# A hand-ordered macaron block (FP4 feed-forward, attention, FP4 feed-forward) on five engines: the order of each engine's program is laid out anew

## The chip, the core and the metric

The kernel runs on one core of a Trainium2 chip. The metric is the device time of one launch in microseconds (us), from runs of the same kernel on the same inputs. A profile is one further execution, seen by the hardware profiler. Engines are named as in the profile: PE (TensorE), DVE (VectorE), ACT (ScalarE), POOL (GpSimd), SP (SyncE, which here only issues transfers).

## The reference

The input x holds 32 sequences of 512 tokens of 256 values, in float32. The result is

```
x = x + 0.5 * ffn(layernorm(x))
x = x + attention(layernorm(x))
x = x + 0.5 * ffn(layernorm(x))

ffn(x):       q(h) @ q(w_down).T   with h = silu(q(x) @ q(w_gate).T) * (q(x) @ q(w_up).T)
q(v):         blocks of 16 values: scale = max(|v|) / 6, v / scale rounded to the FP4 grid, times scale
attention(x): q = x Wq.T + bq, k = x Wk.T + bk, p = softmax(q k.T / 16)
              (I + p - mean(p)) @ x
```

The hidden width of the feed-forward part is 704.

## The kernel before, in words

**Tiles and programs.** A sequence is 4 tiles of 128 tokens. Five kinds of work exist. A *tile* (256 of them) is one feed-forward pass of 128 tokens: gate and up products into `gu_ps`, silu, product `hid`, block maxima, quantization, transposition of the result `h_dq` into `hT`, down product, addition to x. A *front* (64) is layer norm and quantization of a whole sequence ahead of a feed-forward part; its result `f_dq` is transposed into `xT`. An *afront* (32) is the layer norm ahead of attention: `a_xs`, split into float16 parts `xs_hi` and `xs_lo`, both transposed into `aT`, then two projections into `tr_a` (called project), their copies `qT`, `qT_hi`, `qT_lo`, and the small column `rho`. A *query* (64) is attention for 256 tokens: scores into `sc_ps`, maximum, exponential, weights `prob`, their float16 parts `p16`, transposition into `pT`, and two weighted sums (called attend).

**Slots.** `schedule()` lays a list of slots, 8 to an iteration; the iteration `it` runs from -1 to 34. Each slot j = 0 to 7 starts a tile: in slots 0 to 3 one of the first feed-forward part of sequence `it`, in slots 4 to 7 one of the second part of sequence `it - 2`. Queries of sequence `it - 1` start in slots 0 and 2, fronts in slots 0 (second part, sequence `it - 2`) and 4 (first part, sequence `it + 1`), the afront of sequence `it` in slot 6. In a slot, `s.tile[k]` is the tile that was started k slots before (its age), and so with `s.query[k]`, `s.front[k]` and `s.afront[k]`. The four tiles that a front prepares start 4 slots after it.

**Order.** Nothing is planned on the chip. `walk()` makes each of the five engines run its own `emit(s, pair)` for one slot after the other (28 of the iterations in a hardware loop over pairs). Each engine works strictly in the order in which its `emit` is written, and waits on semaphores for what other engines must have done. The ages are each engine's own: POOL multiplies `h_xq` for `s.tile[2]` while ACT and DVE use its result for `s.tile[1]`, so POOL's program lies one slot behind theirs in numbering, and not in time.

The order inside a slot, before:

- SP (L504 to L545): load of x (j = 0), store (j = 3), `xT` of front[2] (L529), first half of query[3]'s `pT` (L501), `aT` from `xs_hi` of afront[2] (L491), `hT` of tile[1] (L542), `aT` from `xs_lo` of afront[2] (L491), second half of query[3]'s `pT`.
- POOL (L556 to L640): `xs_lo` of afront[3] (L563), `f_xn` of front[2] (L575), `f_xq` of front[3] (L582), `a_ve` and `a_rstd` of afront[2] (L588, L590), `h_xq` of tile[2] (L597; the profile calls h_xq, hid, sg and h_t all `tile_area`), `a_xs` (L607), all of query[4]: `s_one`, `s_scale`, `s_nmean`, two `prob` (L626), two low halves of `p16` (L633); `f_ve`, `f_rstd` of front[1].
- ACT (L682 to L818): row sums of afront[1] (L689) and of front[0] (L706), `xs_hi` (L717), `qT` 0 and `qT_hi` 0 of afront[3] (L723, L726), second exponential of query[3] (L732), squares of afront[1] (L741), silu of tile[0] (L748), `qT` 1 and `qT_hi` 1 (L754, L757), `rho`, squares of front[0] (L772), the four of tile[1] (`h_unit`, `h_sigma`, `h_sh`, `h_y` L790), high halves of `p16` of query[3] (L798), `f_sh` and `f_y` of front[1] (L809), first exponential of query[2] (L816).
- DVE (L858 to L1004): `qT_lo` 0 (L862), `f_s` (L866), maxima of query[2] (L870), first attend's addition of query[4] (L876), bias, `f_t` (L896), `f_rs` (L903), `f_q` (L907), `f_sl`, the two `f_dq` (L915, L918), `hid` of tile[0] (L926), `qT_lo` 1 (L931), addition of tile[3] (L941), block maxima (L947, L952), `h_t` of tile[1] (L956), `h_s` (L963), `h_sl` (L968), `h_q` (L972), two `h_dq` (L977, L980), `h_rs` of tile[0] (L987), `f_am` of front[0] (L991), `s_rsum` of query[2] (L998), second attend's addition (L1004).
- PE (L1107 to L1181): gate/up parts 0 and 1 of tile[0], project 0 and rho of afront[3], first attend of query[4], gate/up part 2, project 1, down product of tile[3] (L1158), second attend, scores of query[1]. All other products have line L1085, that of the helper `products`.

`gu_ps` is held once, so gate/up part 1 of a tile waits for `hid` of the tile before.

## Time and profile before

| | us |
|---|---|
| median of 3 runs | 2983.21 |
| lowest, highest | 2982.44, 2983.3 |
| the profiled execution | 2980.94 |
| its span, first to last instruction | 2979.1 |

The span is divided by engine into busy and idle time. For idle time the profile names what ended it, as inferred from semaphores. The products on PE are pipelined, so that a duration is longer than the distance between two starts; for PE the distances in the timeline are read.

### The profile page before, as it was taken

Reading aid. Unit: us, or ns where it says so; the run is one execution under the profiler, and the core shown is the slowest. Engines: PE = TensorE matmul, PEld = TensorE weight load, DVE = VectorE, ACT = ScalarE, POOL = GpSimd, SP = SyncE. Lnnn points to the kernel's source line nnn. Section 1 sums busy time; section 2 is a strip of 40 time slices with the busy share of each in tenths; the row PEclk is TensorE's granted clock in tenths of the full one; section 3 lists DMA queues with packets and bytes.
Section 4 is the critical chain, followed back from the end, with each engine's and each line's share of the span. In section 5 each row is a group of like instructions: output and inputs, shape, how many; then the busy total and the mean of one; then the engine's idle time right before and its main releaser. Section 6 shows DMA issues by size and latency. Waiting matters only on the chain.

```text
span 2979.1 us, 44836 instructions
## 1 busy us (share of the span) xinstructions
PE 2164.5 (73%) x12746; PEld 1228.4 (41%) x12746; DVE 2199.0 (74%) x3833; ACT 1491.9 (50%) x3771; POOL 1318.4 (44%) x1399
## 2 busy tenths in 40 slices
PE   2667777777787777787777787777777777777766
PEld 1334444444444444444434444434444444444433
DVE  5567877787777787787777787777787778787755
ACT  2455555544555554554554454555555555555442
POOL 3245534445535444544444544443544544453432
PEclk9889989898888998898898898988899889898877
DMA  2233433333433333433333433343343343343332
GB/s 58 46 62 71 81 74 69 81 75 68 85 70 71 79 77 68 87 68 75 77 74 69 85 78 71 71 84 66 77 82 69 73 81 69 74 86 69 68 58 55
DMA packets 741699, 216.03 MB, mean 73 GB/s; under 512 B 706465, under 2 KB 741153, under 8 KB 741409
## 3 DMA queue, kind: packets, MB, share of 16 engines
q1 hardware_dynamic: 741408, 212.54, 35.3%
q8 instruction: 136, 2.23, 0.3%
q14 instruction: 155, 1.26, 0.1%
HBM read 19.53 MB, written 16.78 MB: 12 GB/s over the span
## 4 chain that ended last, share of the span: by engine, by line
DVE 32%; PE 20%; issue 17%; POOL 8%; DMA 7%; ACT 6%; SPq 2%; DVEq 1%; POOLq 0%; ACTq 0%
PE gu_ps L1085 6%; PE out_ps L1158 5%; DVE h_q L972 4%; PE tr_a L1085 4%; DMA pT<-p 4%; PE out_ps L1085 4%; DVE tile_area L956 4%; DVE h_am L947 3%; DMA aT<-xs_lo 3%; POOL tile_area L597 3%; DVE f_t L896 3%; DVE tile_area L926 2%; DVE h_sl L968 2%; DVE x_later L941 2%; POOL a_xs L607 2%
## 5 line engine op out<-in xcount | busy, mean ns | idle before, releaser
L1085 PE MATMUL gu_ps<-wgu_hi,xT 128*128 128x512 f16 (+1 forms) x3072 | 980.5, 382 | 137.7 <-DVE tile_area L926 45.0
L597 POOL TENSOR_TENSOR tile_area<-tile_area,h_rs 128x704 f32<-128x704 f32 x256 | 355.1, 1387 | 917.6 <-DVE h_rs L987 598.6
L1085 PE MATMUL gu_ps<-wgu_lo,xT 128*128 128x512 f16 (+1 forms) x1536 | 587.5, 382 | 0.0
L1085 PEld LDWEIGHTS gu_ps<-wgu_hi,xT 128*128 128x128 f16 x3072 | 317.2, 103 | 493.2 <-issue 103.0
L1085 PE MATMUL out_ps<-xs_hi,pT 128*128 128x256 f16 x1024 | 239.2, 319 | 318.8 <-DMA pT<-p 303.0
L1158 PE MATMUL out_ps<-wd_hi,hT 128*128 128x256 f16 x1536 | 363.5, 280 | 21.8 <-DMA hT<-h_dq 21.8
L1158 PE MATMUL out_ps<-wd_lo,hT 128*128 128x256 f16 (+1 forms) x1536 | 376.7, 280 | 0.0
L748 ACT ACTIVATE tile_area<-gu_ps,gu_unit 128x704 f32<-128x704 f32 x256 | 215.1, 840 | 286.7 <-PE gu_ps L1085 286.5
L926 DVE SCALAR_TENSOR_TENSOR tile_area<-gu_ps,gu_unit,tile_area 128x704 f32<-128x704 f32 x256 | 237.0, 926 | 141.8 <-PE gu_ps L1085 90.0
L1085 PE MATMUL tr_a<-aT,m_hi 128*128 128x512 f16 x256 | 105.0, 503 | 269.3 <-DMA aT<-xs_lo 269.2
L956 DVE SCALAR_TENSOR_TENSOR tile_area<-h_y,tile_area 128x704 f32<-128x704 bf16 x256 | 245.8, 960 | 44.2 <-ACT h_y L790 42.7
L790 ACT ACTIVATE h_y<-tile_area 128x704 bf16<-128x704 f32 x256 | 201.3, 786 | 153.5 <-POOL tile_area L597 153.3
L1085 PEld LDWEIGHTS out_ps<-xs_hi,pT 128*128 128x128 f16 x1024 | 114.3, 112 | 382.3 <-issue 331.6
L582 POOL TENSOR_TENSOR f_xq<-f_xn,f_rs 128x1024 f32<-128x1024 f32 x64 | 123.5, 1930 | 253.5 <-DVE f_rs L903 253.5
L972 DVE SCALAR_TENSOR_TENSOR h_q<-h_y,tile_area 128x704 f16<-128x704 bf16 x256 | 228.6, 893 | 0.0
L947 DVE TENSOR_REDUCE h_am<-tile_area 128x44 f32<-128x704 f32 x256 | 224.5, 877 | 0.4
L1085 PEld LDWEIGHTS gu_ps<-wgu_lo,xT 128*128 128x128 f16 x1536 | 158.2, 103 | 146.7 <-issue 20.4
L723 ACT ACTIVATE qT<-tr_a,c_col 128x512 f32<-128x512 f32 x32 | 22.0, 688 | 346.5 <-PE tr_a L1085 346.5
L1158 PEld LDWEIGHTS out_ps<-wd_lo,hT 128*128 128x128 f16 (+1 forms) x1536 | 152.8, 99 | 89.4 <-issue 59.5
L1158 PE MATMUL out_ps<-wd_late,hT 128*128 128x256 f16 x1280 | 187.3, 278 | 0.0
L633 POOL TENSOR_TENSOR p<-prob,p 128x512 f16<-128x512 f32 x128 | 182.0, 1443 | 0.5 <-ACT p L798 0.5
L1158 PEld LDWEIGHTS out_ps<-wd_hi,hT 128*128 128x128 f16 x1536 | 154.8, 101 | 63.2 <-DMA hT<-h_dq 24.8
(146 smaller groups left out, 4472.5 us busy)
## 6 DMA issues: line engine op xcount, KB each, us to landing
x<-in_L_attn_x SPq DMA_DIRECT2D x32, 512.0 KB, 4.5
out<-x_later SPq DMA_DIRECT2D x32, 512.0 KB, 3.1
hT<-h_dq SPq DMA_TRANSPOSE x256, 3.1
pT<-p SPq DMA_TRANSPOSE x128, 3.1
xT<-f_dq SPq DMA_TRANSPOSE x64, 4.3
w_raw<-in_L_ffn_w_down SPq DMA_DIRECT2D x1, 704.0 KB, 7.6
w_raw<-in_L_ffn_w_gate SPq DMA_DIRECT2D x1, 640.0 KB, 4.6
w_raw<-in_L_ffn_w_up SPq DMA_DIRECT2D x1, 640.0 KB, 5.8
```

The costliest lines, as they stand in the source:

```text
L582: g.tensor_tensor(blocks(f_xq[:, :], XB), blocks(f_xn[:, :], XB), per_block(f_rs[:, :], XB), ALU.mult).then_inc(f_xq_done.sem, 1)
L597: g.tensor_tensor(blocks(h_xq[:, n % 2, :], FB), blocks(hid[:, n % 2, :], FB), per_block(h_rs[:, n % 2, 0:FB], FB), ALU.mult).then_inc(xq_ ...
L633: g.tensor_tensor(p16[:, i, 1, :], prob[:, i, :], p16[:, i, 0, :], ALU.subtract).then_inc(p_lo_done.sem, 1)
L748: a_.activation(sg[:, n % 2, :], gu_ps[:, 0:FF], ACT.Silu, scale=gu_unit[:, :]).then_inc(silu_done.sem, 1)
L790: a_.activation(h_y[:, n % 2, :], h_xq[:, n % 2, :], ACT.Abs, scale=LIFT).then_inc(lifted.sem, 1)
L896: v.scalar_tensor_tensor(out=f_t[:, :], in0=f_y[:, :], scalar=ROUND_MIN, in1=f_xq[:, :], op0=ALU.max, op1=ALU.add).then_inc(f_t_done.sem, 1)
L926: v.scalar_tensor_tensor(out=hid[:, n % 2, :], in0=gu_ps[:, FF:GU], scalar=gu_unit[:, :], in1=sg[:, n % 2, :], op0=ALU.mult, op1=ALU.mult) ...
L947: v.tensor_reduce(h_am[:, n % 2, 0:FB], blocks(hid[:, n % 2, :], FB), AX.X, ALU.max, apply_absolute_value=True).then_inc(am_done.sem, 1)
L956: v.scalar_tensor_tensor(out=h_t[:, n % 2, :], in0=h_y[:, n % 2, :], scalar=ROUND_MIN, in1=h_xq[:, n % 2, :], op0=ALU.max, op1=ALU.add).th ...
L972: v.scalar_tensor_tensor(out=h_q[:, n % 2, :], in0=h_y[:, n % 2, :], scalar=ROUND_MIN, in1=h_t[:, n % 2, :], op0=ALU.max, op1=ALU.subtract ...
L1085: ins = t_.matmul(dst, x, y, start=(i == 0), stop=(i == len(todo) - 1))
L1158: ins = t_.matmul(out_bank(turn_down[n]), h, w, start=(i == 0), stop=(i == len(terms) - 1))
```

## The change

The slots stay, and what starts in them. The number of ages goes from 5 to 8, and the order and the ages in all five `emit` functions are written anew. Work that changes its age, or is cut:

| operation | before | after |
|---|---|---|
| PE scores of a query | query[1], last in the slot, one signal | query[2], first in the slot, one signal for each half |
| PE attends | query[4]; the second behind the down product | query[5]; both ahead of the down product |
| PE project 0 and 1, rho | afront[3], rho behind project 0 | afront[3], rho behind project 1 |
| DVE maxima of the scores | query[2], start of the slot | query[1], behind the block maxima |
| DVE h_q and both h_dq | tile[1], behind h_t | tile[2]: h_q first in the slot, h_dq behind hid |
| DVE f_am | front[0], near the end | front[1], second in the slot |
| DVE second f_dq | front[2], ahead of hid | front[2], last but one in the slot |
| ACT exponentials | 0: query[2] last; 1: query[3] | both query[3], h_sh and h_y between them |
| ACT f_y | front[1] | front[3], ahead of the exponential and h_y |
| ACT sums, means, squares of both norms | four tiles together, one mean | two and two, a mean (`f_nm`, `a_nm`) for each half; the sums of an afront's first two tiles already in afront[0] |
| POOL h_xq | tile[2], front and afront work ahead of it | tile[3], near the start of the slot |
| POOL norm of an afront | afront[2], xs_lo afront[3] | all afront[3] |
| POOL a query's weights | query[4] | s_one, s_scale query[4]; the rest query[5] |
| SP hT | tile[1], between the two aT | tile[0], behind pT, aT and xT |
| SP pT, aT, xT | query[3], afront[2], front[2] | query[2], afront[0], front[1] |

The new orders, by engine:

- SP: pT 0 of query[2], load of x, aT from xs_hi, pT 1, aT from xs_lo, xT, hT, store.
- POOL: s_nmean, h_xq, a_ve, prob 0, a_rstd, prob 1, f_ve, low half 0, a_xs, low half 1, f_rstd, f_xq of front[3], f_xn tiles 0 and 1, xs_lo, s_one, f_xn tiles 2 and 3, s_scale.
- ACT: squares 2, 3 of afront[2]; f sums 0, 1; h_sigma; f_y; rho of afront[4]; f_nm first half; exponential 0; high half 1 of query[4]; a_nm first half; f sums 2, 3; h_sh and h_y of tile[2]; f_sh; qT 0; xs_hi; exponential 1; silu of tile[0]; qT_hi 0; a sums 2, 3 of afront[1]; f_nm second half; qT 1; a_nm second half; a squares 0, 1; f squares 0, 1; a sums 0, 1 of afront[0]; f squares 2, 3; high half 0 of query[3]; h_unit of tile[1]; qT_hi 1.
- DVE: h_q of tile[2]; f_am; first attend's addition; bias; hid; f_t; both qT_lo; f_s; first h_dq; second attend's addition; f_rs; second h_dq; block maxima of tile[0]; f_q, f_sl, first f_dq of front[2]; addition of tile[3]; h_am's last reduction; maxima of query[1]; h_sl; h_s; h_t of tile[1]; s_rsum; second f_dq; h_rs.
- PE: scores of query[2]; gate/up 0, 1; attend 0 of query[5]; project 0; gate/up 2; attend 1; project 1 and rho; down product of tile[3].

Cuts from the diff:

```diff
-OUT_TURNS = (("att0", "query", 4), ("down", "tile", 3), ("att1", "query", 4))
-AGES = 5
+OUT_TURNS = (("att0", "query", 5), ("att1", "query", 5), ("down", "tile", 3))
+AGES = 8
...
             def emit(s, pair):
+                if s.query[2] is not None:
+                    turn_probs(s.query[2], 0, pair)
...
+                if s.afront[0] is not None:
+                    turn_tokens(s.afront[0], 0, pair)
+                if s.query[2] is not None:
+                    turn_probs(s.query[2], 1, pair)
+                if s.afront[0] is not None:
+                    turn_tokens(s.afront[0], 1, pair)
+                if s.front[1] is not None:
+                    f = s.front[1]
                     sp.wait_ge(f_dl_done.sem, f_dl_done.at(f + 1, pair))
...
-                if s.query[3] is not None:
-                    turn_probs(s.query[3], 0, pair)
-                if s.afront[2] is not None:
-                    turn_tokens(s.afront[2], 0, pair)
-                if s.tile[1] is not None:
-                    n = s.tile[1]
+                if s.tile[0] is not None:
+                    n = s.tile[0]
                     sp.wait_ge(dl_done.sem, dl_done.at(n + 1, pair))
...
                     sp.dma_start_transpose(hT[:, n % 2, :, :], h_dq[:, n % 2, :]).then_inc(hT_in[n % 2].sem, 16)
-                if s.afront[2] is not None:
-                    turn_tokens(s.afront[2], 1, pair)
-                if s.query[3] is not None:
-                    turn_probs(s.query[3], 1, pair)
...
                 if s.front[0] is not None:
                     f = s.front[0]
+                    act.wait_ge(f_sum_done.sem, f_sum_done.at(TILES * f + 2, pair))
                     if pair is not None or f >= 1:
                         act.wait_ge(f_xn_done.sem, f_xn_done.at(TILES * f, pair))
-                    a_.activation(f_nm[:, :], f_sum[:, :], ACT.Copy, scale=-1.0 / D).then_inc(f_nm_done.sem, 1)
+                    a_.activation(f_nm[:, 0:2], f_sum[:, 0:2], ACT.Copy, scale=-1.0 / D).then_inc(f_nm_done.sem, 1)
...
             def emit(s, pair):
+                if s.tile[2] is not None:
+                    n = s.tile[2]
+                    dve.wait_ge(t_done.sem, t_done.at(n + 1, pair))
+                    v.scalar_tensor_tensor(out=h_q[:, n % 2, :], in0=h_y[:, n % 2, :], scalar=ROUND_MIN,
+                                           in1=h_t[:, n % 2, :], op0=ALU.max, op1=ALU.subtract).then_inc(q_done.sem, 1)
...
+            def scores(half, i):
+
+                tok = slice((2 * half + i) * P, (2 * half + i + 1) * P)
+                return products(sc_ps[:, i, :].rearrange("p (t k) -> p t k", k=P),
+                                [(qT_hi[:, c, tok], qT_lo[:, c, tok], aT[:, 0, :, c, :], aT[:, 1, :, c, :]) for c in range(DC)])
...
             def emit(s, pair):
+                if s.query[2] is not None:
+                    a = s.query[2]
+                    seq, half = a // QPS, a % QPS
+                    if half == 0:
+                        pe.wait_ge(ql_done.sem, ql_done.at(DC * (seq + 1), pair))
+                        pe.wait_ge(rho_done.sem, rho_done.at(seq + 1, pair))
+                    if pair is not None or a >= 1:
+                        pe.wait_ge(exp_done.sem, exp_done.at(2 * a - 1, pair))
+                    scores(half, 0).then_inc(score_full.sem, 1)
+                    if pair is not None or a >= 1:
+                        pe.wait_ge(exp_done.sem, exp_done.at(2 * a, pair))
+                    scores(half, 1).then_inc(score_full.sem, 1)
```

## Rows read from the trace of the kernel before

**Rows 1.** The page: busy time of the engines.
```profile
PE 2164.5 (73%) x12746; PEld 1228.4 (41%) x12746; DVE 2199.0 (74%) x3833; ACT 1491.9 (50%) x3771; POOL 1318.4 (44%) x1399
```

**Rows 2.** The tile of the input: its load in slot 0, count, durations, first and last.
```profile
L512 SPq DMA_DIRECT2D x<-in_L_attn_x x31: 392/411/1142, 68.6 to 2671.8; - x31
```

**Rows 3.** Windows: length, busy us of each engine (x instructions), PEclk, DMA share, GB/s.
```profile
1549.89:1555.44 5.55, 4.55 (x30) 2.86 (x31) 5.48 (x13) 2.46 (x4) 0.00 (x0) 1.00 0.50 96
...
68.60:2671.80 2603.20, 1940.33 (x11493) 1100.14 (x11494) 1959.75 (x3419) 1346.05 (x3428) 1183.07 (x1253) 0.89 0.37 74
```

**Rows 4.** Waits: who for whom, us in total, times, longest.
```profile
PE out_ps L1085 <- DMA pT<-p: 303.0, 90, 8.2
...
PE tr_a L1085 <- DMA aT<-xs_lo: 269.2, 32, 14.8
...
PE gu_ps L1085 <- DMA xT<-f_dq: 43.9, 5, 16.5
```

**Rows 5.** Timeline of SP: start, duration, one iteration's transfer issues.
```profile
1519.69 1.25 SPq L491 DMA_TRANSPOSE aT<-xs_hi  x1
1526.65 1.36 SPq L542 DMA_TRANSPOSE hT<-h_dq  x1
1528.19 1.23 SPq L491 DMA_TRANSPOSE aT<-xs_lo  x1
```

**Rows 6.** Timeline of PE around the wait for aT.
```profile
1531.43 1.03 PE L1085 MATMUL tr_a<-aT,m_hi 128*128 128x512 f16 x2 [7.41 <-DMA aT<-xs_lo]
```

**Rows 7.** The page: transfers from issue to landing, median us.
```profile
pT<-p SPq DMA_TRANSPOSE x128, 3.1
xT<-f_dq SPq DMA_TRANSPOSE x64, 4.3
```

**Rows 8.** Windows of PE after an idle stretch: length, PE busy, PEclk.
```profile
1504.89:1507.02 2.13, 2.13 (x6) 0.50 1.23 193
1507.02:1511.78 4.76, 4.76 (x31) 0.99 0.43 95
```

**Rows 9.** Timeline of POOL.
```profile
1511.44 2.17 POOL L607 TENSOR_SCALAR a_xs<-x_later,a_nm,a_rstd 128x256 f32<-128x256 f32 x4
1517.71 2.12 POOL L563 TENSOR_TENSOR xs_lo<-a_xs,xs_hi 128x1024 f16<-128x1024 f32 x1 [4.10 <-ACT xs_hi L717]
...
1523.14 4.16 POOL L575 TENSOR_SCALAR f_xn<-x_later,f_nm,f_rstd 128x256 f32<-128x256 f32 x4 [0.33 <-POOL f_rstd L640]
...
1555.59 1.39 POOL L597 TENSOR_TENSOR tile_area<-tile_area,h_rs 128x704 f32<-128x704 f32 x1 [9.75 <-DVE s_rsum L998]
...
1583.15 1.93 POOL L582 TENSOR_TENSOR f_xq<-f_xn,f_rs 128x1024 f32<-128x1024 f32 x1
```

**Rows 10.** Timeline of DVE.
```profile
1555.07 0.43 DVE L987 RECIPROCAL h_rs<-h_s 128x45 f32<-128x45 f32 x1
...
1555.44 0.93 DVE L926 SCALAR_TENSOR_TENSOR tile_area<-gu_ps,gu_unit,tile_area 128x704 f32<-128x704 f32 x1
...
1582.10 1.13 DVE L963 TENSOR_SCALAR h_s<-h_am 128x45 f32<-128x45 f32 x1
1583.15 2.03 DVE L968 SCALAR_TENSOR_TENSOR h_sl<-h_s,h_unit,h_sh 128x88 f16<-128x88 f32 x1
```

**Rows 11.** DVE groups: count, busy us and mean ns, idle before.
```profile
L968 DVE SCALAR_TENSOR_TENSOR h_sl<-h_s,h_unit,h_sh 128x88 f16<-128x88 f32 x256 | 134.4, 525 | 0.0
...
L963 DVE TENSOR_SCALAR h_s<-h_am 128x45 f32<-128x45 f32 x256 | 91.3, 357 | 0.2
```

**Rows 12.** Timeline of ACT: an exponential with its table load, h_y, loop branch, f_y.
```profile
1514.44 0.42 ACT L706 ACTIVATE f_scrap<-x_later 128x256 f16<-128x256 f32 x1 [2.16 <-issue]
...
1547.30 1.28 ACT L816 ACT_TABLE_LOAD   x1
1548.59 0.78 ACT L816 ACTIVATE expo<-sc_ps,s_bias,score_unit 128x512 f32<-128x512 f32 x1
...
1585.11 1.06 ACT L809 ACTIVATE f_y<-f_xq 128x1024 bf16<-128x1024 f32 x1 [4.64 <-POOL f_xq L582]
```

More of the change, by code:

```diff
@@ L557, in emit @@
             def emit(s, pair):
+                if s.query[5] is not None:
+                    a = s.query[5]
+                    pool.wait_ge(one_done.sem, one_done.at(a + 1, pair))
+                    pool.sem_inc(pool_passed.sem, 1)
+                    g.tensor_scalar(s_nmean[:, :], s_one[:, :], 1.0, -SP / TOKENS, ALU.add, ALU.mult).then_inc(nmean_done.sem, 1)
+                if s.tile[3] is not None:
+                    n = s.tile[3]
+                    pool.wait_ge(rs_done.sem, rs_done.at(n + 1, pair))
+                    if pair is not None or n >= 2:
+                        pool.wait_ge(t_done.sem, t_done.at(n - 1, pair))
+                    g.tensor_tensor(blocks(h_xq[:, n % 2, :], FB), blocks(hid[:, n % 2, :], FB),
+                                    per_block(h_rs[:, n % 2, 0:FB], FB), ALU.mult).then_inc(xq_done.sem, 1)
@@ L564, in emit @@
+                if s.front[3] is not None:
+                    f = s.front[3]
+                    pool.wait_ge(f_rs_done.sem, f_rs_done.at(f + 1, pair))
+                    if pair is not None or f >= 1:
+                        pool.wait_ge(f_t_done.sem, f_t_done.at(f, pair))
+                    g.tensor_tensor(blocks(f_xq[:, :], XB), blocks(f_xn[:, :], XB),
+                                    per_block(f_rs[:, :], XB), ALU.mult).then_inc(f_xq_done.sem, 1)
                 if s.front[2] is not None:
@@ L643, in _ @@
+                if s.query[4] is not None:
+                    g.tensor_scalar(s_scale[:, :], s_rsum[:, :], SP, 0.0, ALU.mult, ALU.add).then_inc(scale_done.sem, 1)
             for m in range(2):
@@ new lines, in emit @@
+                if s.tile[2] is not None:
+                    n = s.tile[2]
+                    act.wait_ge(unit_done.sem, unit_done.at(n + 1, pair))
+                    a_.activation(h_sh[:, n % 2, :, :], twice(h_s[:, n % 2, 0:FB], FB), ACT.Copy,
+                                  scale=h_unit[:, n % 2:n % 2 + 1]).then_inc(sh_done.sem, 1)
+                    act.wait_ge(xq_done.sem, xq_done.at(n + 1, pair))
+                    if pair is not None or n >= 2:
+                        act.wait_ge(q_done.sem, q_done.at(n - 1, pair))
+                    a_.activation(h_y[:, n % 2, :], h_xq[:, n % 2, :], ACT.Abs, scale=LIFT).then_inc(lifted.sem, 1)
@@ L773, in emit @@
                                       accum_out=f_ss[:, t:t + 1]).then_inc(f_ss_done.sem, 1)
+                if s.afront[0] is not None:
+                    b = s.afront[0]
+                    last = [n for n, x in enumerate(info["tile"]) if x == (1, b, 1)][0]
+                    act.wait_ge(out_added.sem, out_added.at(turn_down[last] + 1, pair))
+                    if pair is not None or b >= 1:
+                        act.wait_ge(a_nm_done.sem, a_nm_done.at(2 * b - 1, pair))
+                    for t in (0, 1):
+                        a_.activation(a_scrap1[:, t, :], x1[:, b % 2, t, :], ACT.Copy, accum_out=a_sum[:, t:t + 1]).then_inc(a_sum_done.sem, 1)
@@ L903, in emit @@
                     v.reciprocal(f_rs[:, :], f_s[:, :]).then_inc(f_rs_done.sem, 1)
+                if s.tile[2] is not None:
+                    n = s.tile[2]
+                    dve.wait_ge(sl_done.sem, sl_done.at(n + 1, pair))
+                    v.tensor_tensor(pairs(h_dq[:, n % 2, FF:2 * FF]), pairs(h_q[:, n % 2, :]),
+                                    per_pair(h_sl[:, n % 2, :, :], FB), ALU.mult).then_inc(dl_done.sem, 1)
+                if s.tile[0] is not None:
+                    n = s.tile[0]
+                    dve.wait_ge(hid_done.sem, hid_done.at(n + 1, pair))
+                    v.tensor_reduce(h_am[:, n % 2, 0:FB], blocks(hid[:, n % 2, :], FB), AX.X, ALU.max,
+                                    apply_absolute_value=True).then_inc(am_done.sem, 1)
                 if s.front[2] is not None:
@@ new lines, in emit @@
+                    v.scalar_tensor_tensor(out=h_t[:, n % 2, :], in0=h_y[:, n % 2, :], scalar=ROUND_MIN,
+                                           in1=h_xq[:, n % 2, :], op0=ALU.max, op1=ALU.add).then_inc(t_done.sem, 1)
+                if s.query[2] is not None:
+                    a = s.query[2]
+                    dve.wait_ge(exp_done.sem, exp_done.at(2 * a + 2, pair))
+                    if pair is not None or a >= 1:
+                        dve.wait_ge(prob_done.sem, prob_done.at(2 * a, pair))
+                    v.reciprocal(s_rsum[:, :], s_sum[:, :]).then_inc(rsum_done.sem, 1)
@@ L982, in emit @@
+                if s.front[2] is not None:
+                    f = s.front[2]
+                    dve.wait_ge(f_sl_done.sem, f_sl_done.at(f + 1, pair))
+                    v.tensor_tensor(pairs(f_dq[:, 1, :]), pairs(f_q[:, :]),
+                                    per_pair(f_sl[:, :, :], XB), ALU.mult).then_inc(f_dl_done.sem, 1)
                 if s.tile[0] is not None:
```

535 lines of the change are left out of this document (279 added, 256 removed).

## Prediction

> **What bounds the kernel now.** Start with the shares [rows 1]: the busiest engines, DVE and PE, work 74% and 73% of the span. No engine is full. The load of x in slot 0 gives the length of an iteration [rows 2]: 30 iterations between its first and last issue, (2671.8 - 68.6) / 30 = 86.8 us. In that stretch DVE is busy 1959.75 us, POOL 1183.07 [rows 3], that is 65.3 and 39.4 us per iteration; DVE idles 21.5. One slot with nothing but tile work and no wait takes 5.55 us, of which DVE is busy 5.48 [rows 3]. Eight such slots are 44 us; the rest of the 65.3 is fronts, queries and the afront.
>
> Where do 21.5 us go? The waits name transfers [rows 4]: the attends wait 303.0 us for pT, the projections 269.2 for aT, per iteration 9.5 and 8.4, and only then does `gu_ps` proceed, on which DVE depends. The timeline of SP shows that the aT wait is no transfer at work [rows 5]: the issue of hT stands between the two halves of aT. `xs_lo` ended at 17.71 + 2.12 = 1519.83 [rows 9], its transfer was issued at 1528.19, 8.4 us later, behind hT at 1526.65, and hT needed h_dq at the end of DVE's slot. PE then sat idle 7.41 us [rows 6]. [...] So what bounds the kernel is not an engine but waits in in-order queues, with DVE's 65.3 us as the floor below them.
>
> **The change part by part.** I follow DVE's new order through the eight slots, with durations from the old rows, and look at each wait for whether its producer is in time. Numbers in this part that have no row are read off the distances of starts in the same timelines, and are estimates.
>
> *Removed.* aT: on SP both halves now stand ahead of hT, so 8.4 us of queueing go. The chain from the addition of an afront's last tile is then: two sums, mean and four squares 3.0; variance and root 1.3; `a_xs` 2.17 and `xs_lo` 2.12 [rows 9]; `xs_hi` 1.1; transfer 3.1 + 0.1; some seven hops of 0.1: 13.6 us. DVE's own work between that addition and the projection is 12 to 14 us (rest of slot 6, slots 7 and 0, start of slot 1). The wait is nearly covered, and what is late next there is `f_am`, below. pT: the attends move one slot later. From `s_rsum` the chain is 0.6 for the small operations, `h_xq` 1.4, two `prob` 1.8, one low half 1.45, transfer 3.2: 8.5 us, against some 11 us until PE gets to attend 0 (rest of two slots, gate/up, scores). Both waits [rows 4] should shrink to near nothing. They cost DVE most of its 21.5 idle us.
>
> *Left or new*, in us per iteration:
>
> (a) xT comes later. The second `f_dq` moves from before hid to the end of slots 2 and 6. Its transfer takes 4.3 [rows 7], then gate/up 0 to 2 of the next tile but one. [...] From slot 2 PE has the scores to do meanwhile: 1.0. Together 3.5.
>
> (b) `f_am` is second in DVE's slot 1 and hid stands behind it. Chain from gate/up 1 in slot 0: silu 0.85, mean 0.2, squares 2.0, variance and root 1.6, `f_xn` between 2.2 and 4.16 [rows 9], I take 3.0 because half of it lies beside DVE work: 7.7 us, against 6.5 of other work. With hops, 1.9.
>
> (c) Table load and exponential 0 now stand ahead of h_y: 1.28 + 0.78 and the accumulator's read [rows 12]. In slot 4 this makes `h_t` 1.3 late; in slot 2 DVE has `f_t` and `f_q` to do, 0.
>
> (d) `f_y` (1.06 [rows 12]) for the front of slot 4 comes behind `f_xq` 1.93 [rows 9], and that behind two `prob` and two low halves: DVE wants `f_t` about 1.2 before it is there.
>
> (e) Branch at the end of the hardware loop: 2.16 once in two iterations [rows 12], hidden now in part, 1.1 then.
>
> (f) Small gaps between DVE instructions: 0.07 in 5.55 [rows 3], 0.8.
>
> Sum (a) to (f): 9.8.
>
> (g) Collisions of DVE and POOL. POOL and certain DVE operations do not run together [rows 9, 10]: `h_s`, 45 values long, took 1.13 and ended with POOL's low half; `h_sl`, mean 0.525 [rows 11], took 2.03 and ended when `f_xq` did (1583.15 + 1.93 = 1585.08). Four `f_xn` took 4.16 beside `h_t`, `h_q` and `h_dq`. Operations that read `gu_ps`, and reductions, pass freely: hid at 1555.44 kept 0.93 beside `h_xq` at 1555.59. Before, hid follows h_rs, and `h_xq` (1.39) runs beside it. Now `h_q` follows h_rs. It is issued 0.1 before POOL hears of h_rs, holds POOL for 0.8, then `h_xq` runs until 2.2 after h_rs, and `h_dq` or `f_t`, due at 1.6, wait 0.55. In slots 1 and 5 `f_am` fills this; in six slots it costs 3.0 together (bounds: 0, and 8 x 1.39 = 11 if POOL goes first). [...]
>
> (h) Halves: three more small ACT operations of 0.2 per iteration. ACT is busy 1346.05 / 30 = 44.9 us [rows 3] and has room: 0. No matrix product is added, nor a transfer.
>
> Sum: 65.3 + 3.0 + 9.8 = 78.1, taken as 78.0 us per iteration instead of 86.8. 32 iterations are worth 282 us. The 200 us outside (setup, fill, drain) I leave as they are; one slot more of depth there is 5 us either way. The profiled execution took 2980.94, 2.3 below the median: 2983.2 - 282 = 2701, I say 2700.
>
> **The rivals.** *Forecast, 2610 to 2790:* the long queueing goes and is replaced by several waits of 1 to 3 us. For it: the sum. Chance 0.48.
>
> *DVE is the bound.* Buffers absorb (a) to (d) and only (e) to (g) stay: 65.3 + 3.0 + 1.9 = 70.2 us, 16.6 saved, 2452. For it: DVE work is the same and each chain misses by little; with less pausing PE's mean clock of 0.89 [rows 3] rises. Against: PE and DVE are tied tile by tile through `gu_ps`. Range 2440 to 2610, chance 0.19.
>
> *Waits grow back.* xT twice and aT once arrive a few us later than in my sum, because POOL, held by DVE, lengthens all three chains: +5 us, 83 us, 2861; 2790 to 2977. [...] Chance 0.22.
>
> *Slower, by collisions.* Before, POOL's long operations ran mostly while DVE stood idle. Now they lie near the slot's middle, beside `h_sl`, `h_s`, `h_t`. A tile hit as there [rows 10] loses 1.13 + 2.03 - 0.357 - 0.525 = 2.3 us beyond the means [rows 11]. In all eight slots this is 18 us, 96 per iteration, 3290 us. The change breaks even if the gain of 8.8 is eaten, so at 1.1 us per slot: four of eight tiles hit. For it: POOL has front, query or afront work in nearly all slots. Against: POOL's total is the same, and blocks DVE only for what is left of an operation. Chance of slower 0.08.
>
> *The change leaves the time alone*: another queue holds hT or aT back just as long. SP's single order would have to bring the same 8 us. Chance 0.03.
>
> **How the numbers follow.** 2700 is the likeliest case. The range leaves out the best part of the DVE case (about 0.08), and the slower end (0.11): 2480 to 2890. Faster by over 0.2% (about 6 us, roughly what runs of this kernel can tell): 0.48 + 0.19 + 0.22 = 0.89. Same 0.03, slower 0.08.
>
> **What would show it.** Loads of x 78 us apart. The wait of tr_a for aT below 3 us each, not 8.4; attends' wait for pT near 0; SP issues aT from xs_lo within 1 us of its end. The wait of gu_ps for xT up from 43.9 us in all to some 100 to 200. DVE waits for f_xn, for h_y and for f_y appear. `h_dq` L977 or `h_xq` longer on average than before, h_sl and h_s about as before; PE's mean clock above 0.89. I am wrong if hid waits for gu_ps as long as before, if h_sl and h_s average over 1 us, or if hT is what PE waits for.

## The result, and the profile after

The changed kernel took 2518.8 us, median of 4 runs (2513.7 to 2520.7), the kernel before 2983.3 beside it: a ratio of 0.844, 95% interval 0.842 to 0.845, or 464 us saved. The profiled execution took 2513.7, its span is 2511.9. Predicted were 2700, range 2480 to 2890.

The changed kernel's page: the engines' busy time (against [rows 1]).
```profile
PE 2054.3 (82%) x12746; PEld 1175.6 (47%) x12746; DVE 2171.5 (86%) x3833; ACT 1489.3 (59%) x3867; POOL 1424.8 (57%) x1399
```
DVE is busy for 27.5 us less than before, PE for 110 less (its mean granted clock rose from 0.89 to 0.97), POOL for 106 more. The same work is packed into less time.

The load of x in slot 0, and the window between its first and last issue, against [rows 2] and [rows 3]; columns as there.
```profile
L513 SPq DMA_DIRECT2D x<-in_L_attn_x x31: 389/392/998, 66.1 to 2268.0; - x31
...
66.10:2268.00 2201.90, 1850.19 (x11575) 1057.14 (x11576) 1943.58 (x3439) 1351.53 (x3537) 1285.29 (x1262) 0.97 0.44 88
```
An iteration takes 2201.9 / 30 = 73.4 us (before 86.8). DVE works 1943.6 / 30 = 64.8 of them (65.3) and idles 8.6 (21.5); POOL works 42.8 (39.4). Of the 467 us between the two profiled executions 30 x 13.4 = 401 lie in this window, 63 behind the last load (244 us of span instead of 307), 3 ahead of the first.

What DVE waited for inside this window, in the kernel before (us in total, times, longest).
```profile
DVE qT_lo L862 <- ACT qT_hi L726: 190.2, 28, 7.6
DVE x_later L876 <- PE out_ps L1085: 153.7, 31, 9.1
DVE tile_area L926 <- PE gu_ps L1085: 69.6, 45, 11.3
...
DVE tile_area L956 <- ACT h_y L790: 35.5, 42, 1.4
...
DVE f_am L991 <- POOL f_xn L575: 25.3, 28, 3.1
```
And in the changed kernel, the same view.
```profile
DVE f_am L960 <- POOL f_xn L663: 76.4, 59, 3.0
DVE tile_area L985 <- PE gu_ps L1177: 55.7, 15, 11.0
DVE tile_area L985 <- ACT tile_area L827: 33.9, 14, 2.9
DVE h_q L955 <- issue: 24.5, 13, 2.1
DVE h_sl L1066 <- ACT h_sh L789: 23.1, 13, 1.9
DVE s_nmax L1062 <- PE sc_ps L1177: 22.2, 45, 3.5
DVE f_t L990 <- ACT f_y L738: 4.6, 2, 2.5
DVE x_later L1052 <- PE out_ps L1273: 3.9, 4, 1.3
DVE tile_area L1079 <- ACT h_y L794: 3.8, 14, 0.4
```
`qT_lo` needs the query, which needs aT; `x_later` L876 needs the attends, which need pT. These two, 344 of the 643 us that DVE idled in this window, are gone. So are most of the waits for `h_y` (35.5 to 3.8) and for the down product (43.8 to 3.9). The wait for `f_xn` has grown (25.3 to 76.4), those for `h_sh` (23.1) and for the scores (22.2) are new, and no wait that is left comes near the two that went. The whole span's waits for transfers say the same (against [rows 4]); pT, 303.0 before, is not in the list any more.
```profile
PE out_ps L1273 <- DMA hT<-h_dq: 138.8, 75, 3.5
...
PE gu_ps L1177 <- DMA xT<-f_dq: 103.0, 43, 17.3
...
PE tr_a L1177 <- DMA aT<-xs_lo: 14.1, 17, 3.4
```
The waits for hT are PE's, 1.9 us each, and they have grown: before they were 21.8 us in all. DVE's list shows 3.9 us for the down products that depend on them, so DVE hardly felt them.

SP's timeline where an afront's tokens are turned, against [rows 5], and POOL's at the same place.
```profile
1221.42 1.23 SPq L491 DMA_TRANSPOSE aT<-xs_lo  x1
1223.50 1.37 SPq L537 DMA_TRANSPOSE hT<-h_dq  x1
```
```profile
1219.13 2.13 POOL L649 TENSOR_TENSOR xs_lo<-a_xs,xs_hi 128x1024 f16<-128x1024 f32 x1 [1.33 <-ACT xs_hi L814]
```
`xs_lo` ends at 1221.26, its transfer is issued 0.16 us later; before, 8.4. Over all 32 sequences the median is 0.16 us, before 7.5.

DVE's groups whose mean changed most, before (busy us, mean ns of one, idle before).
```profile
L977 DVE TENSOR_TENSOR h_dq<-h_q,h_sh 128x704 f16<-128x704 f16 x256 | 147.9, 578 | 20.1
L884 DVE SCALAR_TENSOR_TENSOR s_mneg<-s_nmax,score_unit,rho 128x2 f32<-128x2 f32 x64 | 15.9, 248 | 3.7
```
And after, with `h_s` and `h_sl` of [rows 11].
```profile
L1007 DVE TENSOR_TENSOR h_dq<-h_q,h_sh 128x704 f16<-128x704 f16 x256 | 169.0, 660 | 0.2
L1066 DVE SCALAR_TENSOR_TENSOR h_sl<-h_s,h_unit,h_sh 128x88 f16<-128x88 f32 x256 | 131.8, 515 | 23.1 <-ACT h_sh L789 23.1
...
L973 DVE SCALAR_TENSOR_TENSOR s_mneg<-s_nmax,score_unit,rho 128x2 f32<-128x2 f32 x64 | 83.5, 1305 | 0.1
L1074 DVE TENSOR_SCALAR h_s<-h_am 128x45 f32<-128x45 f32 x256 | 62.7, 245 | 0.2
```
An operation with the same operands as before and another mean has met POOL more often, or less: that is my reading of the means, and pair by pair the trace agrees where it matters. `s_mneg` lay beside POOL's `h_xq` 62 of 64 times, and the long `h_s` of the kernel before beside `prob` or the low halves of `p16` 62 of 63 times. `s_mneg` takes 67.6 us more, the two `h_dq` 36 (21 in the one shown); `h_s` gives 29 back, and `h_t`, `f_t` and `h_q` 18, 22 and 5. That is 104 us of new collisions for 74 of old ones. Summed over all its instructions, DVE's durations grew by 32 us.

DVE's busy time fell by 27.5 us all the same, because it counts a stretch once in which two neighbouring instructions overlap, and they overlap for 59 us more. The small second reduction of `h_am` is the clearest case. Before, it stood directly behind the large one whose result it reads, and began after that had ended; now the addition of tile[3] stands between them, and it begins 0.08 us before its neighbour ends. That alone takes 23 us off DVE's busy time.

POOL paid too: `h_xq` takes 72.3 us more in all, and `s_one` and `s_nmean`, two values each, 46.

### The profile page after: what moved, and what is told of

It reads as the page before. It is cut to its first block and busy times, and to the rows that moved or that the text cites. A ratio compares the mean times of both kernels' runs of the same rounds, so it can differ in the third digit from the quotient of the medians.

```text
span 2511.9 us, 45362 instructions
## 1 busy us (share of the span) xinstructions
PE 2054.3 (82%) x12746; PEld 1175.6 (47%) x12746; DVE 2171.5 (86%) x3833; ACT 1489.3 (59%) x3867; POOL 1424.8 (57%) x1399
## 5 line engine op out<-in xcount | busy, mean ns | idle before, releaser
L1177 PE MATMUL gu_ps<-wgu_hi,xT 128*128 128x512 f16 (+1 forms) x3072 | 942.5, 371 | 125.0 <-DMA xT<-f_dq 103.0
L567 POOL TENSOR_TENSOR tile_area<-tile_area,h_rs 128x704 f32<-128x704 f32 x256 | 427.4, 1669 | 471.3 <-DVE h_rs L1097 471.3
L1177 PE MATMUL gu_ps<-wgu_lo,xT 128*128 128x512 f16 (+1 forms) x1536 | 569.0, 370 | 0.0
L1273 PE MATMUL out_ps<-wd_hi,hT 128*128 128x256 f16 x1536 | 370.4, 283 | 232.6 <-DMA hT<-h_dq 138.8
L1177 PEld LDWEIGHTS gu_ps<-wgu_hi,xT 128*128 128x128 f16 x3072 | 306.2, 100 | 463.3 <-issue 150.1
L955 DVE SCALAR_TENSOR_TENSOR h_q<-h_y,tile_area 128x704 f16<-128x704 bf16 x256 | 223.4, 873 | 24.6 <-issue 24.5
L1079 DVE SCALAR_TENSOR_TENSOR tile_area<-h_y,tile_area 128x704 f32<-128x704 bf16 x256 | 227.5, 888 | 4.7 <-ACT h_y L794 4.6
L657 POOL TENSOR_TENSOR s_one<-s_sum,s_rsum 128x2 f32<-128x2 f32 x64 | 37.8, 590 | 318.1 <-DVE s_rsum L1086 318.1
L1177 PE MATMUL out_ps<-xs_hi,pT 128*128 128x256 f16 x1024 | 189.0, 273 | 17.5 <-DVE x_later L1052 17.1
L1177 PE MATMUL sc_ps<-aT,qT_hi 128*128 128x512 f16 x512 | 161.1, 398 | 23.9 <-DVE qT_lo L997 23.7
L1024 DVE TENSOR_TENSOR h_dq<-h_q,h_sl 128x704 f16<-128x704 f16 x256 | 176.1, 688 | 0.0
L1007 DVE TENSOR_TENSOR h_dq<-h_q,h_sh 128x704 f16<-128x704 f16 x256 | 169.0, 660 | 0.2
```

Source lines behind the costliest of these rows:

```text
L567: g.tensor_tensor(blocks(h_xq[:, n % 2, :], FB), blocks(hid[:, n % 2, :], FB), per_block(h_rs[:, n % 2, 0:FB], FB), ALU.mult).then_inc(xq_ ...
L955: v.scalar_tensor_tensor(out=h_q[:, n % 2, :], in0=h_y[:, n % 2, :], scalar=ROUND_MIN, in1=h_t[:, n % 2, :], op0=ALU.max, op1=ALU.subtract ...
L1007: v.tensor_tensor(pairs(h_dq[:, n % 2, 0:FF]), pairs(h_q[:, n % 2, :]), per_pair(h_sh[:, n % 2, :, :], FB), ALU.mult).then_inc(dh_done.sem, 1)
L1024: v.tensor_tensor(pairs(h_dq[:, n % 2, FF:2 * FF]), pairs(h_q[:, n % 2, :]), per_pair(h_sl[:, n % 2, :, :], FB), ALU.mult).then_inc(dl_don ...
L1079: v.scalar_tensor_tensor(out=h_t[:, n % 2, :], in0=h_y[:, n % 2, :], scalar=ROUND_MIN, in1=h_xq[:, n % 2, :], op0=ALU.max, op1=ALU.add).th ...
L1177: ins = t_.matmul(dst, x, y, start=(i == 0), stop=(i == len(todo) - 1))
```

## The experiments

For each kernel one number is worked out the same way: the length of an iteration (loads of x), and DVE's busy and idle part in it. Ratios are to the kernel before, measured beside each.

| kernel | us, median | ratio, 95% | iteration | DVE busy | idle |
|---|---|---|---|---|---|
| before | 2983.3 | 1 | 86.8 | 65.3 | 21.5 |
| a1_sp_order | 2825.8 | 0.949 (0.945 to 0.952) | 82.0 | 65.6 | 16.4 |
| a2_attend_later | 2902.6 | 0.973 (0.971 to 0.975) | 84.5 | 66.1 | 18.4 |
| a3_both | 2670.9 | 0.895 (0.894 to 0.897) | 77.6 | 66.9 | 10.6 |
| after | 2518.8 | 0.844 (0.842 to 0.845) | 73.4 | 64.8 | 8.6 |
| b1_ht_between | 2957.5 | 0.991 (0.990 to 0.993) | 87.4 | 64.2 | 23.2 |
| c1_at_lo_behind_ht | 2638.3 | 0.884 (0.882 to 0.885) | 77.5 | 64.8 | 12.6 |
| c2_xt_behind_ht | 2855.5 | 0.956 (0.955 to 0.958) | 84.1 | 63.8 | 20.3 |
| b3_fdq_early | 2551.6 | 0.855 (0.854 to 0.856) | 74.6 | 65.8 | 8.9 |
| b6_xshi_behind_silu | 2581.7 | 0.865 (0.864 to 0.866) | 75.3 | 66.2 | 9.1 |
| b5_extra_reduce | 2595.8 | 0.869 (0.868 to 0.870) | 75.8 | 69.6 | 6.2 |
| b78_norms_scores_whole | 2519.6 | 0.843 (0.842 to 0.844) | 73.4 | 64.9 | 8.6 |
| d1_mneg_first | 2508.1 | 0.840 (0.839 to 0.841) | 73.1 | 64.8 | 8.4 |
| best_b6_d1 | 2563.6 | 0.858 (0.856 to 0.860) | 75.4 | 66.2 | 9.2 |

**The two waits, one at a time, in the kernel before.** a1 moves one transfer on SP:
```diff
                     turn_tokens(s.afront[2], 0, pair)
+                if s.afront[2] is not None:
+                    turn_tokens(s.afront[2], 1, pair)
                 if s.tile[1] is not None:
...
                     sp.dma_start_transpose(hT[:, n % 2, :, :], h_dq[:, n % 2, :]).then_inc(hT_in[n % 2].sem, 16)
-                if s.afront[2] is not None:
-                    turn_tokens(s.afront[2], 1, pair)
```


> The kernel before, with one edit: on SP the transfer of aT from xs_lo stands directly behind that from xs_hi, ahead of hT. Queue theory (the 8.4 us between the end of xs_lo and its issue are on the path of every iteration): the wait of tr_a for aT falls from 8.4 to under 2 us per iteration, f_am and hT become late next, 5 to 7 us per iteration are gained, 2760 to 2830 us. Rival, joint order (only the new order of all five engines together brings anything, since each removed wait is replaced at once by the next): under 2 us per iteration, 2920 to 2983 us.

a2 moves attends and their additions one slot on, twice on PE and twice on DVE (the last four lines stand for all four):
```diff
-OUT_TURNS = (("att0", "query", 4), ("down", "tile", 3), ("att1", "query", 4))
-AGES = 5
+OUT_TURNS = (("att0", "query", 5), ("down", "tile", 3), ("att1", "query", 5))
+AGES = 6
...
-                if s.query[4] is not None:
-                    a = s.query[4]
+                if s.query[5] is not None:
+                    a = s.query[5]
```


> The kernel before, with one edit: both attends on PE and their additions on DVE belong to query[5] instead of query[4], one slot later; the weights and pT are made when they were. Queue theory: the attends' wait for pT (9.5 us per iteration) falls to near 0, about 5 us per iteration are gained because DVE idles less than PE waits, 2790 to 2860 us. Joint-order rival: 2920 to 2983 us.

a3 is both.

> The kernel before with both edits (aT halves together on SP, attends one slot later). Queue theory: the two gains add, 10 to 12 us per iteration out of the 13.4 of the whole change, 2600 to 2665 us; the rest of the new order is worth 100 us or less. Joint-order rival: 2850 us or more, the rest of the order is worth 300 us.

The wait for aT, first in a1, then in a3:
```profile
PE tr_a L1085 <- DMA aT<-xs_lo: 131.0, 32, 11.3
```
```profile
POOL xs_lo L563 <- ACT xs_hi L717: 205.9, 32, 7.8
...
DVE tile_area L926 <- ACT tile_area L748: 117.2, 29, 7.7
...
PE tr_a L1085 <- DMA aT<-xs_lo: 51.0, 32, 11.3
```
a1 halves the wait for aT (from 269.2) and saves 159 us, as the queue theory had it, though 4.1 us of wait per iteration are left and not under 2; pT stays at 294.8. a2 ends the wait for pT (1.2 us are left) and saves 82. That is 2902.6 us, between the ranges of the queue theory and of its rival, because ACT becomes late. The list of a3 shows it, and a2's has the same two lines (210.4 and 117.1): POOL waits for ACT's `xs_hi` (69.9 us before), and hid for ACT's silu (24.8 before). Together they save 314 of the 464 us, more than 159 + 82 = 241: in a3 the wait for aT is 51.0, and not the 131.0 of a1, so each alone leaves part of its gain in the other's wait. a3 missed the queue theory's 2600 to 2665 us by 6, and the rest of the new order is worth more than the 100 us that I had allowed it, 152 us: 4.2 per iteration, of which the table gives half to DVE's idle time (10.6 to 8.6) and half to its busy time (66.9 to 64.8).

**The order on SP, undone in the changed kernel.** b1 puts hT between the halves of aT as before; since it then also stands ahead of xT, its edit moves two things. c1 and c2 do one each: c1 has only the half of aT from `xs_lo` behind hT.
```diff
-                if s.afront[0] is not None:
-                    turn_tokens(s.afront[0], 1, pair)
...
                     sp.dma_start_transpose(hT[:, n % 2, :, :], h_dq[:, n % 2, :]).then_inc(hT_in[n % 2].sem, 16)
+                if s.afront[0] is not None:
+                    turn_tokens(s.afront[0], 1, pair)
```
c2 leaves both halves of aT in front, and has hT ahead of xT.
```diff
                     turn_tokens(s.afront[0], 1, pair)
+                if s.tile[0] is not None:
...
+                    sp.dma_start_transpose(hT[:, n % 2, :, :], h_dq[:, n % 2, :]).then_inc(hT_in[n % 2].sem, 16)
                 if s.front[1] is not None:
...
-                if s.tile[0] is not None:
...
-                    sp.dma_start_transpose(hT[:, n % 2, :, :], h_dq[:, n % 2, :]).then_inc(hT_in[n % 2].sem, 16)
```


> The changed kernel, with one undo: on SP hT stands again between the two halves of aT. Queue theory: in slot 6 xs_lo must wait for h_dq of the tile; in the trace of the changed kernel h_dq ends 2 us after xs_lo could be issued, plus 1.4 us for the issue, so aT lands 3.5 us later and 2 to 4 us per iteration are lost, 2580 to 2650 us. Rival (the SP order does not matter any more once the other programs are shifted): 2515 to 2530 us.

> The changed kernel; on SP only the transfer of aT from xs_lo moves behind hT (xT keeps its place ahead of hT). The run with hT between the halves of aT had also put xT behind hT, and its waits name xT (460 us) before aT (119 us). Theory aT (the place of aT carries its loss): 2800 us or more. Theory xT (the place of xT carries it): aT lands some 3.5 us later, 2 to 4 us per iteration, 2580 to 2650 us.

> The changed kernel; on SP only xT moves behind hT of the same slot. hT there waits for h_dq of the slot after, 2.7 to 3.5 us later than f_dq, and its issue takes 1.4. Theory xT: twice per iteration xT is 4 to 5 us later, PE idles 6 us and then runs at its lower clock, 8 to 12 us per iteration, 2780 to 2900 us. Theory aT: under 2 us per iteration, 2530 to 2580 us.

The wait for aT in c1 (14.1 in the changed kernel), then the waits of c2:
```profile
PE tr_a L1177 <- DMA aT<-xs_lo: 106.1, 30, 5.5
```
```profile
DVE tile_area L985 <- PE gu_ps L1177: 406.9, 68, 10.9
PE gu_ps L1177 <- DMA xT<-f_dq: 377.6, 64, 17.2
```
b1 fell far outside what was expected, because its edit moved more than I had reckoned. c1 and c2 part the two: half of aT behind hT costs 119 us, xT behind hT 337; together 456, about b1's 439. Each lies in the range of the theory that the loss is mainly xT's. With hT ahead of both, next to nothing of the change's gain is left (ratio 0.991), though the other four programs are those of the changed kernel. The larger of the two is one that I had not priced: in c2 xT waits until the tile's `h_dq` is done, PE stands idle meanwhile, and hid then waits 407 us for `gu_ps`.

PE's timeline in c2 at such a place (in brackets, the idle time before and what ended it):
```profile
1203.30 0.61 PE L1177 MATMUL gu_ps<-wgu_hi,xT 128*128 128x512 f16 x1 [6.09 <-DMA xT<-f_dq]
```
The clock granted to PE over the next 2.13 us was 0.50 there, and 0.50 to 0.67 after all 48 waits for xT of 4.6 to 6.5 us in c2.

In the changed kernel the same wait is 1.77 in one iteration and some 3.1 in the next, below.

**The new small waits.** b3 takes the one for xT away, by putting the second `f_dq` right behind the first on DVE:
```diff
                                     per_pair(f_sh[:, :, :], XB), ALU.mult).then_inc(f_dh_done.sem, 1)
+                if s.front[2] is not None:
+                    f = s.front[2]
+                    dve.wait_ge(f_sl_done.sem, f_sl_done.at(f + 1, pair))
+                    v.tensor_tensor(pairs(f_dq[:, 1, :]), pairs(f_q[:, :]),
+                                    per_pair(f_sl[:, :, :], XB), ALU.mult).then_inc(f_dl_done.sem, 1)
```


> The changed kernel; on DVE the second f_dq stands directly behind the first instead of last but one in the slot, so xT is issued some 2 us earlier. Theory of late xT (term a of the prediction: the wait of gu_ps for xT, 128 us in all, is exposed): 1 to 2 us per iteration gained, 2455 to 2490 us. Rival (DVE is busy 88% of an iteration and what PE loses by xT is covered; h_rs and the h_xq chain come 0.6 later in these slots instead): 2510 to 2530 us.

b6 takes the one for silu away: the block of `xs_hi` moves behind silu on ACT.
```diff
-                    a_.activation(xs_hi[:, :, :], a_xs[:, :, :], ACT.Copy).then_inc(xs_hi_done.sem, 1)
...
                     a_.activation(sg[:, n % 2, :], gu_ps[:, 0:FF], ACT.Silu, scale=gu_unit[:, :]).then_inc(silu_done.sem, 1)
+                if s.afront[2] is not None:
...
+                    a_.activation(xs_hi[:, :, :], a_xs[:, :, :], ACT.Copy).then_inc(xs_hi_done.sem, 1)
```


> The changed kernel; on ACT the copy xs_hi stands behind the silu of the same slot instead of ahead. In the trace of the changed kernel ACT waits 2.9 us for a_xs before xs_hi, the silu stands behind it, and hid waits 2.4 us for the silu, once in most iterations. Theory: 1 to 1.5 us per iteration gained, 2470 to 2490 us. Rival (xs_hi itself is late then, by up to 1 us, xs_lo and aT with it, and POOL's h_xq behind xs_lo): no gain, 2510 to 2540 us.

Each kernel lost the wait that its edit aimed at, and both became slower, by 33 and 63 us, outside the ranges of both theories. First b3's waits and groups, then b6's:
```profile
DVE tile_area L985 <- ACT tile_area L827: 39.6, 16, 3.6
...
PE gu_ps L1177 <- DMA xT<-f_dq: 32.6, 5, 17.3
...
L955 DVE SCALAR_TENSOR_TENSOR h_q<-h_y,tile_area 128x704 f16<-128x704 bf16 x256 | 234.3, 915 | 25.9 <-issue 25.7
L1007 DVE TENSOR_TENSOR h_dq<-h_q,h_sh 128x704 f16<-128x704 f16 x256 | 181.6, 710 | 0.2
```
```profile
DVE tile_area L985 <- PE gu_ps L1177: 110.5, 33, 10.8
...
DVE tile_area L985 <- ACT tile_area L820: 8.2, 2, 7.0
...
L1007 DVE TENSOR_TENSOR h_dq<-h_q,h_sh 128x704 f16<-128x704 f16 x256 | 203.7, 796 | 0.2
```
hid did not come earlier at this place in either. In every second iteration of the changed kernel it waits there, 12 times 2.36 us for silu and twice 3.86 for `gu_ps`. Without the late xT (b3) it still waits 2.37 for silu in 14 iterations; without `xs_hi` ahead of silu (b6) it waits some 2.2, and three times 3.86, for `gu_ps` (the clock granted to PE over the 2.13 us behind the wait for xT was 1.00 at the former and 0.54 to 0.68 at the three), that is for PE, which had to wait for xT. The two waits lie side by side, and each edit took away the one that hid the other. Both edits together were not tried.

Why the kernels became slower, and not just no faster, the table says. b3's iteration is 1.2 us longer, of which 1.0 is DVE being busy with the same instructions; b6's is 1.9 longer, 1.4 of it busy. DVE's idle time as a whole did not grow by more than 0.5. `h_q` and `h_dq` slid onto POOL's operations: in b6 the first `h_dq` meets `xs_lo`, now late, 27 times and takes 49 us longer by it than undisturbed, in the changed kernel 15 times and 8 us. One such place in b6:
```profile
944.38 2.13 POOL L649 TENSOR_TENSOR xs_lo<-a_xs,xs_hi 128x1024 f16<-128x1024 f32 x1 [2.56 <-ACT xs_hi L827]
944.44 2.45 DVE L1007 TENSOR_TENSOR h_dq<-h_q,h_sh 128x704 f16<-128x704 f16 x1
```
In b3 it is mostly `h_xq` that the first `h_dq` meets (36 us by the same count, against 27). Neither theory had this: all of them reckoned in waits.

**Collisions by themselves.** d1 moves `s_mneg` and `s_bias` ahead of `h_q`, so that they start before POOL's `h_xq`:
```diff
+                if s.query[2] is not None:
...
+                    v.scalar_tensor_tensor(out=s_mneg[:, :], in0=s_nmax[:, :], scalar=score_unit[:, :], in1=rho[:, 2 * half:2 * half + 2],
...
                 if s.tile[2] is not None:
                     n = s.tile[2]
                     dve.wait_ge(t_done.sem, t_done.at(n + 1, pair))
```


> The changed kernel; on DVE the two small operations on the bias of a query stand ahead of h_q instead of behind it. In the trace of the changed kernel s_mneg (2 values) takes 1.305 us on average, because POOL's h_xq runs. Theory of free order: it falls to 0.25, 1 us twice per iteration gained, 2450 to 2490 us. Rival, exchange (DVE must wait for POOL's h_xq once in each slot, whichever two-input operation meets it): h_q grows by what s_mneg loses, 2505 to 2530 us.

DVE's groups in d1:
```profile
L966 DVE SCALAR_TENSOR_TENSOR h_q<-h_y,tile_area 128x704 f16<-128x704 bf16 x256 | 283.4, 1107 | 24.9 <-issue 24.7
...
L962 DVE TENSOR_TENSOR s_bias<-s_mneg,rho 128x2 f32<-128x2 f32 x64 | 27.9, 436 | 3.5
...
L957 DVE SCALAR_TENSOR_TENSOR s_mneg<-s_nmax,score_unit,rho 128x2 f32<-128x2 f32 x64 | 7.8, 122 | 0.1
```
`s_mneg` falls from 1305 to 122 ns (-75.7 us in all), `h_q` rises by 60.0 and `s_bias` by 17.6: the blockade was passed on to the next instruction, and DVE's sum stayed (2171.5 and 2170.8). What shrank is POOL's `h_xq`, 395.8 us in all instead of 427.4, and DVE's idle time by 0.2 per iteration; that the 11 us come from there was not tried apart. It is the fastest kernel of the study, if by little: the two intervals, each against its own runs of the kernel before, just miss each other.

**Is DVE the bound now?** b5 computes the block maxima of each tile twice, 0.88 us of DVE per slot and nothing for anyone else.
```diff
+                    v.tensor_reduce(h_extra[:, :], blocks(hid[:, n % 2, :], FB), AX.X, ALU.max,
+                                    apply_absolute_value=True).then_inc(extra_done.sem, 1)
                     v.tensor_reduce(h_am[:, n % 2, 0:FB], blocks(hid[:, n % 2, :], FB), AX.X, ALU.max,
```


> The changed kernel with more work on DVE: in each slot the block maxima are computed twice, the first time into a tensor that nobody reads. [...] Theory DVE bound (the idle time is a fixed share of chains, which the added work lengthens too): the whole 6.4 us is paid, 2519 + 205 = 2724 us. Rival (waits on others bound the iteration and DVE has slack in it): under half is paid, 2530 to 2620 us.

The window between the loads of x, in b5 (columns as in [rows 3]):
```profile
66.50:2341.00 2274.50, 1893.84 (x11575) 1071.78 (x11576) 2088.56 (x3671) 1349.80 (x3537) 1274.50 (x1262) 0.94 0.45 85
```
Eight more starts 0.80 us apart are 6.4 us per iteration, against 8.6 of idle time. None of the 256 added operations took over 0.89 us, though 168 lay beside one of POOL by more than 0.05 us. DVE's busy time grew by only 4.8, because `h_sl` and `h_s` became shorter (44 us in all: they meet POOL less). The iteration is 2.4 longer, the other 2.4 fell into idle time. Over the kernel 77 of 256 x 0.80 = 205 us are paid, 38%. That is the rival's case. DVE is close to being the bound, but it is not it.

**The halves.** b78 does the norms' sums and means whole again, and lets the scores wait for both exponentials.

> The changed kernel without the halves: on ACT the sums of tiles 0 and 1 of both norms stand directly ahead of those of tiles 2 and 3 (an afront's in afront[1]), each first mean directly behind, and PE waits for both exponentials of the query before ahead of its first half of scores. Theory (the halves only fill gaps of ACT, which has 27 us of room per iteration): within 15 us of 2519. Rival (the halves shorten the chain from x1 to aT and f_xn, which is on the path): 1 to 2 us per iteration lost, 2550 to 2590 us.

0.8 us of difference, less than the runs of one kernel differ: the halves that b78 undoes do nothing. The squares, `a_xs` and `f_xn` stay two and two in it, and were not tried.

**A better kernel** was tried from b6 and d1.

> The changed kernel with xs_hi behind the silu on ACT and the two operations on a query's bias ahead of h_q on DVE. If the first gains (theory of the run with that edit alone) and the second keeps its 11 us, 2455 to 2480 us; if the first brings nothing, 2500 to 2515 us.

It has b6's loss (iteration 75.4, DVE 66.2), stays behind the changed kernel and lies outside both ranges.

## Why the prediction was right, and by what it missed

**Direction and mechanism** came out as forecast: an in-order queue held aT, a missing slot pT. a1 and c1 show the first, a2 the second, and DVE's waits for the query and for the attends, 344 us, are gone. **The range** held the result, but the case that I called likeliest did not: 2518.8 us is faster than its 2610 to 2790 and lies among the 2440 to 2610 of "DVE is the bound", most of which the range of 2480 to 2890 had taken in. That the range held it is owed to the rival.

Most signs that I named came: SP issues within 1 us, tr_a's waits below 3 us each on average, xT's up to 103, a longer `h_xq` (1387 to 1669 ns), a clock of 0.97. Of the three waits of DVE that were to appear, none was new: the one for `f_xn` grew, the one for `h_y` shrank, and the one for `f_y` stayed small (2.8 to 4.6). Two signs were chosen badly. hid's wait for `gu_ps` was to shrink, and went only from 69.6 to 55.7, since the saving showed elsewhere; 35.0 of the 55.7 are its first four waits, while the pipeline fills. And I was to be wrong if hT was what PE waits for: it is now PE's longest wait for a transfer (138.8 us), but DVE feels 3.9 of it.

**The size was off by 181 us**: 464 saved, not 282. The iteration is 73.4, not 78.0, which makes 4.6 x 32 = 147; the other 34 are the step "The 200 us outside (setup, fill, drain) I leave as they are". The 307 us behind the last load are some 3.5 iterations, and shrink with them, by 63 us.

The terms of the sum, each as predicted and as measured in us per iteration:

- (g), collisions: +3.0 predicted (six slots of 0.55 make 3.3). DVE's busy time went from 65.3 to 64.8, so the term is -0.5. This is the step that failed, 3.5 of the 4.6. I priced new collisions (`h_xq` against what follows `h_q`), and they came, in `h_dq` and `s_mneg`, at about that price: 104 us, or 3.2. But the 65.3 to which I added them held old ones (`h_s`, `h_t`, `f_t`, `h_q`, 74 us or 2.3), which the same change took away, and it held stretches in which neighbours did not overlap and now do, another 1.9. The floor of 65.3 was neither free of what I then added, nor fixed. The old ones in numbers: in the kernel before `h_s` took 0.18 us in the median and up to 2.11, `h_sl` 0.30 and up to 2.03, and the `h_s` of [rows 10] ended at 1583.23, POOL's low half beside it at 1581.39 + 1.80 = 1583.19. What I had passing freely did: hid never took over 0.95 us, the block maxima 0.87 to 0.89, `f_am` 1.16 to 1.22, though 158 of 256, 126 of 256 and 59 of 64 lay beside an operation of POOL by more than 0.05 us.
- (a), xT late: 3.5. Of this 1.0 is for slot 2. The other 2.5, for slot 6, was my estimate of PE pausing some 5 us and then losing 1.7 at a low clock, and no run shows that term. What they show in its place: in the kernel before the clock granted over 2.13 us was 0.50 to 0.57 after each of PE's 34 pauses of 4.5 to 5.8 us behind the first load of x ([rows 8] lies behind one of 2.57), but in the changed kernel no wait of PE for xT is over 3.23 us from 330 us to the last load of x. Without the 35.0 in the fill DVE waits 20.7 us for `gu_ps` by PE, and 33.9 for silu: 54.6 / 30 = 1.8. The sign was right; the parts were smaller, and the place below shows how they come.
- (b), `f_am`: 1.9; measured 76.4 / 30 = 2.5.
- (c), h_y behind the exponential: 1.3; measured 3.8 / 30 = 0.1. (d), `f_y`: 1.2; measured 0.15. Both were counted from DVE being in time everywhere else; where it waits 2.5 us for `f_am` or hid, those who feed it next have that much more time. That is my reading; no run took the wait for `f_am` away to see (c) and (d) come back.
- (e), the branch: 1.1. DVE itself loses 24.5 us by it, 13 times. Its 13 waits for `h_sh`, 23.1 us, fall in the same iterations, right behind ACT's own idle time at the branch (33.8 us, 13 times). Together 47.6 / 30 = 1.6.
- (f), small gaps: 0.8; what DVE's list of waits leaves of its idle time is 0.3. (h), halves: 0; b78 shows it for those that it undoes.
- Not foreseen: the scores 0.7, the fill 1.2, and 0.2 in small waits.

All of DVE's idle time: 9.8 predicted, 8.6 measured. 6.5 of it falls to (a) to (f), 2.1 to what was not foreseen. Slot 0 of one iteration, the changed kernel, engine by engine: PE at the wait for xT.
```profile
1215.62 0.39 PE L1177 MATMUL gu_ps<-wgu_hi,xT 128*128 128x512 f16 x1 [1.77 <-DMA xT<-f_dq]
1215.84 0.38 PE L1177 MATMUL gu_ps<-wgu_lo,xT 128*128 128x512 f16 x1
```
ACT and DVE there:
```profile
1217.91 1.06 ACT L814 ACTIVATE xs_hi<-a_xs 128x1024 f16<-128x1024 f32 x1 [2.86 <-POOL a_xs L611]
1218.88 0.83 ACT L827 ACTIVATE tile_area<-gu_ps,gu_unit 128x704 f32<-128x704 f32 x1
...
1219.74 0.95 DVE L985 SCALAR_TENSOR_TENSOR tile_area<-gu_ps,gu_unit,tile_area 128x704 f32<-128x704 f32 x1 [2.36 <-ACT tile_area L827]
```
I had 5 us of idle PE and then a low clock. Here it is 1.77, and the products start 0.22 us apart, at a granted clock of 1.00. hid waits all the same, since silu stands behind `xs_hi` on ACT, and that waits 2.86 us for POOL's `a_xs`; my walk left out this place in ACT's order. b6 shows that xT alone would have cost hid nearly as much, 2.17 us. In the other iterations, those with the branch, PE idles 2.9 to 3.2 us for xT (13 times), the granted clock over the next 2.13 us is 0.50 to 0.73 in 12 of them, and hid waits for `gu_ps` 0.95 to 2.48 us in nine. So the long pause with the low clock that I had forecast for every iteration came in every second one.

**The rivals.** "DVE is the bound" (2452 us, 70.2 per iteration) came nearer the result than the forecast, in the size of an iteration (off by 3.2 and 4.6) and in the time (off by 67 and 181). That is in part luck: it put (a) to (d) at nothing, which are 4.6 us, and (e) to (g) at 4.9, which are 1.4. b5 shows that its mechanism does not hold: with DVE as the bound all of the extra work would have been paid. "Waits grow back" and "slower, by collisions" are out: DVE's collisions grew by 30 us in all, 1 per iteration, where the one needed 5 and the other 18. That the two engines hold each other up, d1's three rows show again; what went wrong was my account of how much of it was there before.

**Still open:** where exactly the 152 us between a3 and the changed kernel arise was not taken apart by an edit. The lists of both only say what went: hid's wait for silu (117.2 to 33.9 us) and longer means of `qT_lo`, `h_s` and `f_t` (34, 26 and 23 us). Why the changed kernel loses by b3 and b6 was not shown by an edit that brings the collisions alone.
